# An adjacency stream of a two-layer graph network stored by partition, with rows of a partition contiguous

### What does this kernel compute?

```python
def layer0(h, adj, W, b):
    a = (adj == 1).astype(h.dtype)
    deg = jnp.sum(a, axis=1, keepdims=True)
    return (jnp.einsum('ij,jf->if', a, h) / deg) @ W.T + b

def layer1(h, adj, W, a):
    wh = h @ W
    e = wh @ a[:128] + (wh @ a[128:]).T
    e = jnp.where(e > 0, e, 0.2 * e)
    e = jnp.where(adj > 0, e, -9e15)
    return jax.nn.elu(jax.nn.softmax(e, axis=-1) @ wh)

h = jnp.maximum(_layernorm(x), 0.0)
x = x + layer0(h, adj, W0, b0)
h = jnp.maximum(_layernorm(x), 0.0)
x = x + layer1(h, adj, W1, a1)
```

### What does the change do?

The adjacency lies in memory as 128 rows, one for each partition. A row holds the 8 KB pieces of all 256 steps of this partition one behind the other, 2 MB, and then 1,024 unused int32 (4 KB). A load of a step takes one 8 KB piece out of each of the 128 rows, at a distance of 2 MB plus 4 KB. The order of the loads, their sizes, their buffers and all else in the program are the same; STEPS and TILE have the values that they had.

```diff
--- before.py
+++ after.py
@@ -28,6 +28,7 @@
 BLOCKS = 16
 LAST_TILES = [(2, 2), (2, 1, 1), (1, 1, 1, 1)]
 OWN_FIRST = 2
+STRIPE_PAD = 1024
 X_PARTS = [2, 2, 4, 4, 4]
 X_CUTS = [2, 4, 8, 12]
 LEAK = 0.2
@@ -47,8 +48,8 @@
 def two_layer_gnn(nc, x, adj, par, out):
     D = par.shape[2]
     TJ = x.shape[0] // (BLOCKS * P * D)
-    STEPS = adj.shape[0]
-    TILE = adj.shape[2]
+    STEPS = BLOCKS * BLOCKS
+    TILE = (adj.shape[1] - STRIPE_PAD) // STEPS
     HALVED = [STEPS - 2, STEPS - 1]
     HALF_TILE = TILE // 2
     BLK = TJ * P
@@ -327,11 +328,11 @@
                     if own_steps_upto(g - ADJ_RING):
                         sp.wait_ge(gt_made, own_steps_upto(g - ADJ_RING))
                 if g < STEPS - 1:
-                    sp.dma_start(adj_in[:, g % ADJ_RING], adj[g]).then_inc(adj_loaded[g % ADJ_RING], 16)
+                    sp.dma_start(adj_in[:, g % ADJ_RING], adj[:, g * TILE:(g + 1) * TILE]).then_inc(adj_loaded[g % ADJ_RING], 16)
                 else:
                     for half, loaded in enumerate([adj_loaded[g % ADJ_RING], last_loaded]):
                         part = slice(half * HALF_TILE, (half + 1) * HALF_TILE)
-                        sp.dma_start(adj_in[:, g % ADJ_RING, part], adj[g][:, part]).then_inc(loaded, 16)
+                        sp.dma_start(adj_in[:, g % ADJ_RING, part], adj[:, g * TILE + half * HALF_TILE:g * TILE + (half + 1) * HALF_TILE]).then_inc(loaded, 16)
             for b in range(STRIP_BANKS):
                 lo, hi = strip_tiles(b)
                 sp.wait_ge(out_made, b + 1)
@@ -1020,8 +1021,9 @@
                 first += n
             ordered[b] = np.concatenate(parts)
         parts = np.split(rows[order].transpose(1, 0, 2, 3), X_CUTS, axis=1)
+        stripes = ordered.reshape(BLOCKS * BLOCKS, P, tj * blk).transpose(1, 0, 2).reshape(P, -1)
         in_maps.append({"in_x": np.concatenate([part.reshape(-1) for part in parts]),
-                        "in_adj": ordered.reshape(BLOCKS * BLOCKS, P, tj * blk), **shared})
+                        "in_adj": np.pad(stripes, ((0, 0), (0, STRIPE_PAD))), **shared})
 
     nc = bacc.Bacc("TRN2", target_bir_lowering=False, num_devices=1, dynamic_dma_scratch_size=2048)
     arrays = {k: in_maps[0][k] for k in ("in_x", "in_adj", "in_par")}
```

### What does the profiler show before the change?

One profiled execution on the slowest core, in us unless ns is written; L12 is line 12 of the kernel. 1 busy time (PEld: TensorE's weight loads), 2 busy tenths in 40 slices (PEclk: granted clock), 3 DMA queues, 4 the chain that ended last, 5 costly groups with the idle time before them and its releaser, 6 DMA issues.

```text
span 837.3 us, 13454 instructions; the slowest of 8 cores (829.6 to 837.3 us)
## 1 busy us (share of the span) xinstructions
PE 657.3 (79%) x5374; PEld 547.3 (65%) x5374; DVE 549.6 (66%) x1113; ACT 208.0 (25%) x439; POOL 25.4 (3%) x28
## 2 busy tenths in 40 slices
PE   3897657667789798888888878687886878878896
PEld 2786545445568687676767767565675757766685
DVE  6866538577676667656675766656556577657667
ACT  5682118668420201001020010201001020112222
POOL 0000000000000000000000000000000000100000
PEclk9999998999989999998999999999899999999998
DMA  8999999999999999999999999999999999999990
GB/s 269 337 345 341 332 335 341 342 339 323 342 343 346 328 339 341 340 333 336 336 342 341 339 335 341 342 336 340 327 345 331 343 341 329 330 344 340 338 303 34
DMA packets 38366, 274.35 MB, mean 328 GB/s; under 512 B 4256, under 2 KB 4640, under 8 KB 5280
## 3 DMA queue, kind: packets, MB, share of 16 engines
q1 hardware_dynamic: 38304, 273.50, 96.7%
HBM read 272.96 MB, written 0.52 MB: 327 GB/s over the span
## 4 chain that ended last, share of the span: by engine, by line
DMA 81%; DVE 11%; PE 3%; ACT 2%; issue 1%; SPq 1%; DVEq 0%; ACTq 0%
DMA adj_in<-in_adj 81%; DVE eq L647 7%; PE agg_ps L877 2%; DVE xs L678 2%; ACT gt L402 1%; DVE stats L684 1%; PE strip_ps L908 0%; SPq L330 0%; PE strip_ps L851 0%; SPq L315 0%; PE side_ps L859 0%; PE strip_ps L859 0%; DVE mean_var L687 0%; DVE scale_deg L674 0%; ACT y L439 0%
## 5 line engine op out<-in xcount | busy, mean ns | idle before, releaser
L877 PE MATMUL agg_ps<-h,eq 128*128 128x257 f16 x4096 | 519.4, 282 | 154.5 <-DVE eq L647 149.0
L877 PEld LDWEIGHTS agg_ps<-h,eq 128*128 128x128 f16 x4096 | 400.3, 101 | 259.5 <-DVE eq L647 186.5
L647 DVE TENSOR_SCALAR eq<-adj_in 128x2048 f16<-128x2048 int32 (+1 forms) x258 | 314.9, 1221 | 246.2 <-DMA adj_in<-in_adj 243.3
L908 PE MATMUL strip_ps<-y,prob 128*128 128x129 f32 x1024 | 126.3, 277 | 2.3 <-DVE prob L753 2.3
L908 PEld LDWEIGHTS strip_ps<-y,prob 128*128 128x128 f32 x1024 | 120.8, 194 | 3.6 <-issue 1.8
L413 ACT ACTIVATE agg_raw<-agg_ps 128x257 f32<-128x257 f32 x63 | 23.6, 386 | 367.3 <-PE agg_ps L877 365.9
L753 DVE SCALAR_TENSOR_TENSOR prob<-r_row,g_col,mask 128x1024 f32<-128x1024 f32 (+1 forms) x66 | 82.5, 1252 | 2.2
L402 ACT ACTIVATE gt<-adj_in,cst 128x2048 uint8<-128x2048 int32 x32 | 63.3, 1997 | 47.1 <-DMA adj_in<-in_adj 47.1
L358 POOL TENSOR_TENSOR xs<-xs,par_s 128x512 f32<-128x512 f32 x16 | 20.2, 1262 | 688.7 <-DVE xs L678 628.9
L427 ACT ACTIVATE log_var<-mean_var,cst 128x4 f32<-128x4 f32 (+2 forms) x22 | 6.5, 296 | 127.9 <-DVE mean_var L687 127.9
L678 DVE SCALAR_TENSOR_TENSOR xs<-agg_raw,scale_deg,xs 128x128 f32<-128x128 f32 x126 | 36.8, 348 | 1.5
(11 more groups left out here) (91 smaller groups left out, 173.9 us busy)
## 6 DMA issues: line engine op xcount, KB each, us to landing
adj_in<-in_adj SPq DMA_DIRECT2D x255, 1024.0 KB, 17.4
xs<-in_x SPq DMA_DIRECT2D x3, 1024.0 KB, 18.7
xs<-in_x SPq DMA_DIRECT2D x2, 512.0 KB, 5.9
adj_in<-in_adj SPq DMA_DIRECT2D x2, 512.0 KB, 12.7
out_rows<-adj_in SPq DMA_DIRECT2D x2, 192.0 KB, 2.0
par_s<-in_par SPq DMA_DIRECT2D x1, 320.0 KB, 6.2
out_rows<-adj_in SPq DMA_DIRECT2D x1, 128.0 KB, 1.8
```

Source lines behind the costliest of these rows:

```text
L647: nc.vector.tensor_scalar(eq[:, g % EQ_RING, part], adj_in[:, g % ADJ_RING, part], 1.0, None, ALU.is_equal).then_inc(eq_made, 1)
L877: mm = nc.tensor.matmul(agg_ps[:, bank_of(p, i), 0:HW], eq[:, g % EQ_RING, k * width + i * P:k * width + (i + 1) * P], h[:, s * columns + ...
L908: mm = nc.tensor.matmul(strip_out(i), prob[:, n % PROB_RING, i * P:(i + 1) * P], y[:, y_of(n), :], start=(n == 0 and i % PER_BANK == 0), s ...
```

### What were the times without the change?

| | |
|---|---|
| Median of three runs | 840.41 us (837.6 to 842.45) |
| Profiled execution, own time | 839.07 us |
| Its span, slowest core | 837.3 us (cores from 829.6 to 837.3) |
| Busy: PE, PEld, DVE, ACT | 79%, 65%, 66%, 25% of the span |
| HBM read | 272.96 MB, 327 GB/s over the span |
| Packets of DMA | 38,366, mean 328 GB/s |
| Adjacency loads | 255 of 1,024 KB and 2 of 512 KB |
| TensorE's granted clock, mean | 0.967 (core 7) |

### What was expected?

The prediction took the bandwidth of the adjacency loads to bound the kernel. Nothing removed gave 840.4 + 0, and about +2 us for scattered rows made 842 us, range 826 to 872.

### Did it help?

The kernel now needs 12.4% more time.

The changed kernel takes 944.29 us (median of four runs, 942.65 to 946.34) against 840.16 us for the kernel before in the same comparison: ratio 1.124, 95% interval 1.120 to 1.128. It is 104 us slower.

What follows compares the result with a forecast made beforehand.

Steps and rivals of the forecast that it cites:

- What bounds the kernel: Adjacency loads: 81% of the chain of waits, DMA share 1.00 at 337 to 338 GB/s; bandwidth, not latency, sets the pace.
- each per cent on a packet costs 8 us: Adjacency streaming: every per cent on an 8 KB packet's 0.388 us moves roughly 800 us of streaming by 8 us.
- six loads are queued nearly all the time: Adjacency buffers: 17.4 us a load plus 1.24 us compare, over 6 buffers, is 3.1 us a step.
- What the change removes or adds: Whole kernel: no byte, packet, wait or instruction removed; only the distance of the 8 KB rows changes, so 840.4 + 0.
- No sign that the memory gains from 1 MB in one piece, so plus 2 us: Adjacency loads: steady rate shows no gain from contiguity; scattered rows meeting in the same memory part add about 2 us.
- The allowance of 2 us: Adjacency loads: about +2 us for scattered rows that meet in the same part of the memory.
- The way to slower: Adjacency packets 2 MB apart disturb each other, take 4% longer (0.403 us): plus 32 us, to 872 us; slower chance 0.37.
- My sum: Whole kernel: 840.4 + 0, with about +2 us for scattered rows, predicted 842 us.
- The way to faster: Adjacency loads: if contiguous order makes packets queue, 345 GB/s becomes the mean, saving about 16 us, to 824; faster chance 0.25.

### Why was the prediction wrong?

**The main cause.** The change puts the partitions 2 MB plus 4 KB apart, and 4 KB is too little above 2 MB. At a distance of exactly 2 MB the same loads crawl at 131 GB/s (2,085 us); with 2 KB more they reach 248 GB/s (1,105 us), with 4 KB more 290 GB/s (944 us), and with 8 KB more 328 GB/s (836 us), where the kernel before has 327 GB/s and took 839 us beside it. Nothing but this pad differs in the program of these four; with it the alignment of the pieces changes, and pieces at odd multiples of 4 KB, in a run with pieces 12 KB apart, cost nothing (835.6 us). The loads hold 81% of the chain of waits before and 82% after, so the loss goes into the time at full weight: 80 us are longer packets (16 DMA engines in packets for 890 us each instead of 810), 25 us are DMA engines without a packet of the loads' queue.

**What bounds the kernel: right, but for one thing.** I had said that the loads alone set the end and that each per cent on a packet costs 8 us. The chain is 82% adjacency loads after the change, VectorE is busy 549 us in both kernels, and packets longer by 10% (the mean 8 KB packet went from 0.386 to 0.425 us) cost 80 us, which is 8 us a per cent. I had also said that six loads are queued nearly all the time, so that bandwidth and not latency sets the pace. After the change some DMA engines run dry, which is the idle time below.

**What the change removes or adds: right.** Same 13,454 instructions and 38,366 packets.

**No sign that the memory gains from 1 MB in one piece, so plus 2 us: the step that failed.** The premise holds: with pieces 12 KB apart, with pieces 128 KB apart over 16 MB, and with pieces 2 MB plus 8 KB apart over 256 MB the kernel took 834.7 to 836.0 us. The conclusion does not follow from it. Rows of a kernel with one distance (8 KB) say nothing of another distance, and I treated the new one as scatter, where it is a regular distance that leaves only 4 KB above 2 MB. The allowance of 2 us had to be 104 us.

**The way to slower: right in kind, mis-sized.** I had named packets of 128 places 2 MB apart that disturb each other, at 4% on a packet and 872 us. The effect is of that kind, but being 2 MB apart is not what causes it: with 8 KB of pad the places are as far apart and nothing is lost. A packet took 10% more and not 4%, and I had given slower a chance of only 0.37. The packets do not grow evenly: the median stays at 0.309 us, but packets above 1.5 us go from 0.03% to 1.38%. A load is complete when the last of its 16 parts has landed; the median time between first and last part rose from 6.1 us to 10.9 us on the slowest core (4.8 to 8.7 us before and 10.2 to 11.0 us after, by core). With six buffers this can empty the queue of the faster DMA engines: in the stretch from 401 to 566 us the DMA share falls to 0.93, and 7 of 41 loads are issued when parts of the newest queued load have already landed, which happens at no load before the change. My sum had no term for idle time, 25 of the 105 us; what share of it comes about in this way is open.

**The way to faster: no sign of it.** No layout tried ran faster than the order in memory of before, beyond the 3 or 4 us that single runs do not resolve. Pieces 12 KB, 128 KB, and 2 MB plus 8 KB apart gave 328 GB/s over the span, against 327 before, so no order tried moves the ceiling.

The Trainium skill, on the page "DMA: Bandwidth & Descriptors", section "Latency and other measured facts", states that row distances at large powers of two slow copies of 128 partitions between tensors in HBM (164 GB/s in each direction at 2 MiB, for tiles of 16 KiB rows) and that 4 KiB of pad restored the full rate at 4 MiB. The first half agrees with the run here at exactly 2 MB (131 GB/s, loads of 8 KB rows). The second does not carry over to this kernel at 2 MB: 4 KB of pad left 290 GB/s, and 8 KB gave the full rate. The page calls aliasing of the partitions' streams over the memory's channels an inference; no run here shows more of the mechanism than that, at these distances, the remainder above 2 MB decides.

**What stays open.** Which part of an address decides, and what in the memory it selects, is not settled. Pieces of 4 KB instead of 8 KB at the same distance took 969 us, slow at the same steps, so one suspect within a load is ruled out: that a piece of 8 KB and its neighbour, 4 KB further modulo 2 MB, overlap by half. Such an overlap between loads under way together is not tested. That the 128 starts span only 512 KB modulo 2 MB (1 MB with 8 KB of pad) fits all runs, but is argued from them and not isolated. Why the steps around 0 and 128, 1 MB apart along a partition's row, are the slow ones is open too. On the slowest core they took 4.8 us a step at the start, where the kernel before took 3.5, and 4.1 to 4.2 around step 128, where it took 3.2; the steps between took 3.1 to 3.5, and those at the end 3.7. Whether the packets that compete are those of one core or those of neighbouring cores wasn't tried.

### What carries over to other kernels?

If a load gathers rows at a regular distance, treat the distance as a quantity of its own: a multiple of 2 MB cost a factor of 2.5, and a small pad gave back only a part. Ask how far the starts of all rows of one load spread in the remainder above the power of two, number of rows times pad, and measure two pads, not one. Here 128 rows with 8 KB of pad, 1 MB in all, lost nothing, and so did a smaller distance (128 KB); with 4 KB of pad, 512 KB in all, the loss remained. A pad as large as the piece is not enough by itself: pieces of 4 KB with 4 KB of pad took 969 us. In a profile the sign of such a half-cured distance was an unchanged median packet, a ragged line of GB/s and stretches with a DMA share well below 1.00 (0.93) in a kernel that waits for loads.

### What did the runs show of the hardware that was not expected?

- The remainder's effect is graded: 0, 2, 4 and 8 KB above 2 MB gave 131, 248, 290 and 328 GB/s over the span, with 2,085, 1,105, 944 and 836 us.
- A contiguous megabyte a step is worth nothing by itself: 128 pieces of 8 KB at 12 KB or 128 KB run at the same rate.
- At exactly 2 MB, in the stretch from 500 to 700 us, the DMA engines were occupied for 0.84 of the time and the rate was 130 GB/s, as in the stretches where they were occupied throughout.
- TensorE's granted clock, full or half in each record of the trace, has a lower mean in the kernels in which TensorE waits longer for data: 0.967 before (core 7), 0.928 after (core 1), and 0.674 to 0.694 on the cores at exactly 2 MB. Its busy time rose from 657 to 687 us. The loads hold 82% of the chain and TensorE 5% (3% before), so the clock can hold a small part of the loss at most; it was not isolated.
